# A gather buffer with two slots instead of three, refilled in quarters, in a graph network's edge stage

## Chip, cores and metric

One core of one Trainium2 chip. The metric is the device time of one execution in microseconds. The kernel before takes 7534.16 us, the median of 3 runs (7527.73 to 7536.69).

## What is computed

The reference runs three graph attention layers over 6250 nodes and 200000 edges (sorted by target), with 8 heads of 32 channels. Two of them have edge attributes; the third adds self loops and is followed by a feed-forward block. In each layer the core is:

```python
xp = (x @ W).reshape(-1, Hh, C)
alpha = leaky_relu(a_src[src] + a_dst[dst] + a_edge, 0.2)
m = segment_max(alpha, dst)
ex = exp(alpha - m[dst])
alpha = ex / (segment_sum(ex, dst) + 1e-16)
out = segment_sum(xp[src] * alpha[:, :, None], dst)
```

Each edge needs the row of its source node, so 200000 rows are gathered per layer.

## The kernel before

The program runs in phases: `setup`, `nodes_in`, `edges` three times (layers 0 to 2) and `nodes_out`. All of the change lies in `edges`.

The edges are cut into tiles of 128. Two tiles (J = 2) make a step, whose edges all point into one window of 128 target nodes; 8 steps (S), that is 16 tiles (G), make a macro step. A layer has 104 macro steps. For each macro step M:

- GpSimd gathers 16 tiles of rows from `htab` (in DRAM) into a slot of `gbuf`, one indirect DMA per tile (L713). `gbuf` has SLOTS slots of 16 tiles; M uses slot M % SLOTS. Ahead of the first gather GpSimd waits until the matmuls of macro step M - SLOTS have all been summed.
- TensorE computes the target and edge part of the logits (`logits`, L811 and L815).
- VectorE adds the source part out of the gathered rows (`add_sources`, L953), for which the whole batch of 16 must have landed.
- A chain between TensorE and VectorE finds the maximum of each segment: `turn_logits` (L834), `tile_maxima`, `move_ends` (L838), `carries`, `move_carries` (L842), `maxima`, `turn_maxima` (L847), `differences` (L1001). ScalarE takes the exponentials (L748, L750).
- VectorE multiplies the rows by the weights, four tiles at a time (`weigh`, L928, groups 0 to 3).
- TensorE scatters: each step multiplies its one-hot matrices with its two tiles of rows into a PSUM bank (`sums`, L828, which the trace shows as four matmuls a step) and increments `summed`. VectorE adds the bank to the accumulator (L939).

The order on each engine is written out by hand in its `body(M)`, which interleaves the scatter of macro step M with the chain for M+1. On TensorE: steps 0 and 1 of M; `turn_logits(M+1)`; the node projection L860 in some bodies; steps 2 and 3; `move_ends(M+1)`; steps 4 and 5; `move_carries(M+1)`; step 6; `turn_maxima(M+1)`; step 7; `logits(M+2)`. On VectorE: `weigh(M, 0)`, a rescale (L946), node work in some bodies, `add_sources(M+1)`, `weigh(M, 1)`, and then the additions, the maxima of M+1 and groups 2 and 3. Layers 0 and 1 handle a finished window of nodes between, 49 times in 104 bodies; in layer 1 that work on VectorE is long (a residual and a layer norm, from L1031 on). SyncE loads the other inputs of a macro step into double buffers.

GpSimd has no other work in the edge layers than the gathers.

Of the kernel before, what the change touches and what calls it, by code (L numbers as in the profile page):

```python
# [25 lines left out]
J = 2  # L26
S = G // J
# [8 lines left out]
PAD_BLOCK = -(-E // STEP) * J  # L36
NB = PAD_BLOCK + J
REC = 2 * P + 4
SLOTS = 3
BANKS = 4  # L40
NO_NODE = 1 << 14
FF = 4 * F
# [517 lines left out]
def edges(nc, sem, A, m, d, psum, l):  # L560
# [6 lines left out]
    tab_in = [sem(f"tab_in{b}" + n_) for b in range(2)]  # L567
    gathered = [sem(f"gathered{k}" + n_) for k in range(SLOTS)]
    (onehot_t_ready, onehot_ready, pre_ready, alpha_ready, turned, ends_ready, ends_t, carry_ready, carried, max_ready,
# [19 lines left out]
    with ExitStack() as ctx:  # L589
        def sb(name, shape, dt=F32):  # L590
            return ctx.enter_context(nc.sbuf_tensor(name + n_, shape, dt))
        gbuf = sb("gbuf", [P, SLOTS, G, W])
        onehot = sb("onehot", [P, 2, G, P])
# [41 lines left out]
        def windows_of(eng, M):  # L635
            _, w = nc.values_load_multi_w_load_instructions(m["of"][0:1, M * G:(M + 1) * G:J], engines=[eng],
                                                            min_val=0, max_val=WINDOWS)
            return w
# [7 lines left out]
        with nc.Block() as block:  # L646
            @block.sync
            def _(sp):
                def load_macro(M):
                    b = M % 2  # L650
                    if M >= 2:
                        sp.wait_ge(onehot_t_ready, M - 1)
                        sp.wait_ge(shift_ready, M - 1)
                    sp.dma_start(dl[:, b, :, :].rearrange("p t e -> p (t e)"),
                                 d["nd"][M * G:(M + 1) * G, :].rearrange("t e -> (t e)").partition_broadcast(P)
                                 ).then_inc(dl_in[b], 16)
                    if has_ea:
                        _, at = nc.values_load_multi_w_load_instructions(
                            m["of"][32:33, M * G:(M + 1) * G:J], engines=[ENG.SP], min_val=0, max_val=PAD_BLOCK)
                        if M >= 2:  # L660
                            sp.wait_ge(pre_ready, M - 1)
                        for s in range(S):
                            t = s * J
                            q = t % (G // 2) * ED
                            sp.dma_start(ea[q:q + J * ED, b, t // (G // 2), :],
                                         A["ea_b"][bass.ds(at[s], J), :, :].rearrange("j d e -> (j d) e")
                                         ).then_inc(ea_in[b], 16)
                    if M >= 2:
                        sp.wait_ge(max_ready, M - 1)
                    sp.dma_start(link[:, b, :], d["link"][M * G:(M + 1) * G, :, :].rearrange("t h e -> (t h) e")  # L670
                                 ).then_inc(link_in[b], 16)
                    if M >= 2:
                        sp.wait_ge(carry_ready, M - 1)
                    sp.dma_start(tab[:, b, :], d["tab"][M, :].partition_broadcast(H)).then_inc(tab_in[b], 16)
# [30 lines left out]
            @block.gpsimd  # L705
            def _(pool):
                for M in range(MACROS):
                    if M >= SLOTS:
                        pool.wait_ge(summed, (M - SLOTS + 1) * S)
                        pool.nop(nofuse=True)  # L710
                    for t in range(G):
                        at = M * G + t
                        pool.indirect_dma_start(  # L713
                            out=gbuf[:, M % SLOTS, t, 0:ROW], out_offset=None, in_=d["htab"][l],
                            in_offset=bass.IndirectOffsetOnAxis(ap=m["src_t"][:, at:at + 1], axis=0),
                        ).then_inc(gathered[M % SLOTS], 16)

# [685 lines left out]
```

## Time and profile before

| | |
|---|---|
| median of 3 runs | 7534.16 us |
| the profiled execution | 7530.53 us, span 7528.8 us |
| busy TensorE (matmul) | 5409.0 us, 72% of the span |
| busy VectorE | 4759.8 us, 63% |
| busy GpSimd | 4791.5 us, 64% |
| busy ScalarE | 3788.1 us, 50% |
| busy share of the DMA engines | 34.2% for the gathers, 12.9% for the rest |
| mean granted TensorE clock | 0.775 |

The three edge layers fill the span from about 246 to 7000 us. Busy shares are means over layers that have different limits, and GpSimd's row does not count the gaps between its instructions. The granted clock is given as a share of 2.4 GHz.

### The profile page before, as it was taken

To read this page: it belongs to the slowest core of one execution; us is meant where nothing else is said; L and a number is where in the kernel's file an instruction comes from. 1 tells how busy PE (TensorE), PEld (TensorE's weight loads), DVE (VectorE), ACT (ScalarE), POOL (GpSimd) and SP (SyncE) were. 2 spreads that over 40 slices of the span, in tenths; PEclk is the share of its full clock that TensorE was granted. 3 is DMA by queue.
4 is the path that set the end of the run, shared out by engine and by line. 5 is a ranking of instruction groups with operands and counts; after the bars stand their busy time and mean duration, and the time that the engine had idled before them with its cause. 6 is when DMAs were issued, how large, how long until landed. Compare 5 with 4: busy or idle time off the path is not lost. (4 is left out here: it accounts for less than half of the span.)

```text
span 7528.8 us, 129608 instructions
## 1 busy us (share of the span) xinstructions
PE 5409.0 (72%) x31185; PEld 3997.7 (53%) x31185; DVE 4759.8 (63%) x13320; ACT 3788.1 (50%) x7585; POOL 4791.5 (64%) x5058
## 2 busy tenths in 40 slices
PE   2677777777776667667767766667777777777777
PEld 2555555555554555555555555445555555555566
DVE  2366666666665676777676777656666666666555
ACT  0555555555554444444444444355555555555344
POOL 1577777777775666666666666477777777777000
PEclk7777878777777777777777777777777777778899
DMA  6455555555554544444445444344444444444211
GB/s 117 128 148 149 147 150 148 147 151 147 150 148 115 139 132 134 132 135 133 133 131 137 131 133 133 99 137 138 139 139 138 140 137 139 139 137 137 57 53 45
DMA packets 508697, 983.60 MB, mean 131 GB/s; under 512 B 131204, under 2 KB 305963, under 8 KB 507992
## 3 DMA queue, kind: packets, MB, share of 16 engines
q0 software_dynamic: 242336, 683.47, 34.2%
q1 hardware_dynamic: 265656, 291.85, 12.9%
q8 instruction: 306, 5.01, 0.3%
q14 instruction: 399, 3.27, 0.1%
HBM read 927.53 MB, written 47.28 MB: 129 GB/s over the span
## 5 line engine op out<-in xcount | busy, mean ns | idle before, releaser
L713 POOL DMA_INDIRECT gbuf_e<-htab,src_t x4992 | 4740.4, 950 | 2156.9 <-issue 1490.5
L828 PE MATMUL psum<-gbuf_e,onehot_e 128*128 128x264 f32 (+1 forms) x9984 | 3332.8, 484 | 273.4 <-DVE gbuf_e L928 265.0
L828 PEld LDWEIGHTS psum<-gbuf_e,onehot_e 128*128 128x128 f32 x9984 | 2227.3, 236 | 848.7 <-DVE gbuf_e L928 289.6
L928 DVE TENSOR_TENSOR gbuf_e<-gbuf_e,psum 128x1024 f32<-128x1024 f32 x1248 | 1513.7, 1213 | 1171.4 <-issue 1171.3
L728 ACT ACTIVATE onehot_e<-iota,nd_t 128x128 f32<-128x128 f32 x4992 | 1486.8, 387 | 1.0 <-PE psum L828 1.0
L748 ACT ACTIVATE psum<-dif_e 128x128 f32<-128x128 f32 x312 | 87.7, 281 | 2343.3 <-DVE dif_e L1001 2343.3
L939 DVE TENSOR_TENSOR acc<-acc,psum 128x264 f32 (+1 forms) x2496 | 1060.8, 425 | 225.9 <-DVE acc L939 193.6
L815 PE MATMUL psum<-a_dst,onehot_t_e 128*128 x14976 | 930.1, 175 | 373.8 <-issue 353.0
L815 PEld LDWEIGHTS psum<-a_dst,onehot_t_e 128*128 128x128 bf16 x14976 | 843.5, 108 | 530.6 <-issue 421.2
L740 ACT ACTIVATE onehot_t_e<-dl_e,pidx 128x2048 bf16<-128x2048 bf16 x312 | 621.0, 1990 | 273.9 <-DMA dl_e<-nd_dram 273.9
L811 PE MATMUL psum<-webd,ea_e 128*128 128x64 f32 x832 | 236.0, 379 | 676.6 <-issue 647.0
L732 ACT ACTIVATE onehot_e<-onehot_e 128x2048 f32<-128x2048 f32 x312 | 596.1, 1911 | 9.9
L742 ACT ACTIVATE onehot_t_e<-onehot_t_e 128x2048 bf16<-128x2048 bf16 x312 | 596.0, 1910 | 9.9
L811 PEld LDWEIGHTS psum<-webd,ea_e 128*128 128x128 f32 x832 | 176.4, 264 | 758.6 <-issue 758.6
L953 DVE TENSOR_TENSOR alpha_e<-psum,gbuf_e 128x128 f32<-128x128 f32 x312 | 116.0, 372 | 507.8 <-DMA gbuf_e<-htab,src_t 481.5
L834 PE MATMUL psum<-ident,alpha_e 128*128 128x128 f32 x312 | 126.1, 404 | 344.1 <-DVE alpha_e L955 343.8
L1177 POOL DMA_DIRECT2D out<-y_o x25 | 18.2, 728 | 539.9 <-DVE y_o L1353 539.9
L834 PEld LDWEIGHTS psum<-ident,alpha_e 128*128 128x128 f32 x312 | 61.3, 196 | 433.5 <-DVE alpha_e L955 417.8
L771 ACT ACTIVATE row_e<-psum 128x264 f32<-128x264 f32 x98 | 38.2, 390 | 471.4 <-PE psum L860 466.8
L847 PE MATMUL psum<-ident,mx_e 128*128 128x128 f32 x312 | 103.6, 332 | 149.3 <-DVE mx_e L992 149.3
L1249 PE MATMUL psum<-w_o,g_o 128*128 128x256 f32 x800 | 205.8, 416 | 0.0
L962 DVE TENSOR_TENSOR_SCAN fwd_e<-link_e,psum 128x128 f32<-128x128 f32 x312 | 129.8, 416 | 115.9 <-PE psum L834 114.7
(231 smaller groups left out, 4738.6 us busy)
## 6 DMA issues: line engine op xcount, KB each, us to landing
dl_e<-nd_dram SPq DMA_DIRECT2D x312, 512.0 KB
gbuf_e<-htab,src_t POOLq DMA_INDIRECT x4992
ea_e<-in_ea_b SPq DMA_DIRECT2D x1664, 16.0 KB
link_e<-link_dram SPq DMA_DIRECT2D x312, 64.5 KB
htab<-row_e SPq DMA_DIRECT2D x98, 132.0 KB, 2.5
link_dram<-link_s SPq DMA_DIRECT2D x13, 516.0 KB, 17.6
htab<-row_n SPq DMA_DIRECT2D x25, 264.0 KB
row_o<-htab SPq DMA_DIRECT2D x25, 264.0 KB
```

The costliest lines, as they stand in the source:

```text
L713: pool.indirect_dma_start(out=gbuf[:, M % SLOTS, t, 0:ROW], out_offset=None, in_=d["htab"][l], in_offset=bass.IndirectOffsetOnAxis(ap=m["s ...
L728: last = X.activation(onehot[:, M % 2, t, :], m["iota"][:, :], ACT.Abs, bias=m["nd_t"][:, at:at + 1])
L732: X.activation(onehot[:, M % 2, :, :], onehot[:, M % 2, :, :], ACT.Relu, bias=1.0, scale=-1.0).then_inc(onehot_ready, 1)
L740: ch.inc(X.activation(onehot_t[:, b, :, :], dl[:, b, :, :], ACT.Abs, bias=m["pidx"][:, 0:1]))
L742: X.activation(onehot_t[:, b, :, :], onehot_t[:, b, :, :], ACT.Relu, bias=1.0, scale=-1.0).then_inc(onehot_t_ready, 1)
L811: X.matmul(psA[:, c:c + G // 2 * H], ea[:, b, half, :], m["webd"][:, l, :, :].rearrange("p t h -> p (t h)"), start=True, stop=False)
L815: last = X.matmul(psA[:, t * H:(t + 1) * H], onehot_t[:, b, t, :], a3[:, bass.ds(w[t // J], 1), q, :].rearrange("p o h -> p (o h)"), start ...
L828: last = X.matmul(psM[:, step % BANKS, 0:W], onehot[:, M % 2, t + j, :], gbuf[:, M % SLOTS, t + j, :], start=j == 0, stop=j == J - 1)
L834: X.transpose(psT, alpha[:, :], m["ident"][:, :]).then_inc(turned, 1)
L928: V.tensor_tensor(rows, rows, exP[:, t, :].unsqueeze(3).to_broadcast([P, 4, H, C]), ALU.mult).then_inc(weighted, 1)
L939: V.tensor_tensor(acc_of(w[s]), acc_of(w[s]), psM[:, step % BANKS, 0:W], ALU.add).then_inc(added, 1)
L1249: last = X.matmul(psum[:, 4 + b, 0:F], v["g"][:, f, b * P:(b + 1) * P], v["w2"][:, f, :], start=f == 0, stop=f == FT - 1)
```

## The change

The buffer has two slots instead of three. The wait of GpSimd is cut in four: ahead of tiles 0, 4, 8 and 12 it waits for the scatter of the corresponding steps (the first 2, 4, 6 and 8) of macro step M - 2. Nothing else differs.

```diff
-SLOTS = 3
+SLOTS = 2
...
                 for M in range(MACROS):
-                    if M >= SLOTS:
-                        pool.wait_ge(summed, (M - SLOTS + 1) * S)
-                        pool.nop(nofuse=True)
                     for t in range(G):
                         at = M * G + t
+                        if M >= SLOTS and t % 4 == 0:
+                            pool.wait_ge(summed, (M - SLOTS) * S + (t + 4) // J)
+                            pool.nop(nofuse=True)
                         pool.indirect_dma_start(
                             out=gbuf[:, M % SLOTS, t, 0:ROW], out_offset=None, in_=d["htab"][l],
                             in_offset=bass.IndirectOffsetOnAxis(ap=m["src_t"][:, at:at + 1], axis=0),
```

## Rows read from the trace of the kernel before

**Rows 1.** The page's costliest groups: busy us, mean ns; idle before, and releaser.

```profile
L713 POOL DMA_INDIRECT gbuf_e<-htab,src_t x4992 | 4740.4, 950 | 2156.9 <-issue 1490.5
...
L953 DVE TENSOR_TENSOR alpha_e<-psum,gbuf_e 128x128 f32<-128x128 f32 x312 | 116.0, 372 | 507.8 <-DMA gbuf_e<-htab,src_t 481.5
```

**Rows 2.** Timeline, one body of layer 2: start us, length us, engine [idle before <-releaser].

```profile
5902.58 1.06 POOL L713 DMA_INDIRECT gbuf_e<-htab,src_t  x1 [0.30 <-issue]
...
5905.59 0.38 DVE L953 TENSOR_TENSOR alpha_e<-psum,gbuf_e 128x128 f32<-128x128 f32 x1 [2.77 <-DMA gbuf_e<-htab,src_t]
...
5907.48 2.10 PE L828 MATMUL psum<-gbuf_e,onehot_e 128*128 128x272 f32 x8 [0.50 <-DVE gbuf_e L928]
...
5915.05 1.08 PE L828 MATMUL psum<-gbuf_e,onehot_e 128*128 128x272 f32 x4
...
5922.92 3.96 PE L828 MATMUL psum<-gbuf_e,onehot_e 128*128 128x272 f32 x8
...
5925.59 0.38 DVE L953 TENSOR_TENSOR alpha_e<-psum,gbuf_e 128x128 f32<-128x128 f32 x1 [3.02 <-DMA gbuf_e<-htab,src_t]
```

**Rows 3.** Timeline of VectorE: the adds of macro steps 1 and 103, each layer.

```profile
288.13 0.37 DVE L953 TENSOR_TENSOR alpha_e<-psum,gbuf_e 128x128 f32<-128x128 f32 x1 [6.79 <-DMA gbuf_e<-htab,src_t]
...
2336.43 0.38 DVE L953 TENSOR_TENSOR alpha_e<-psum,gbuf_e 128x128 f32<-128x128 f32 x1 [0.37 <-DMA gbuf_e<-htab,src_t]
...
2416.70 0.38 DVE L953 TENSOR_TENSOR alpha_e<-psum,gbuf_e 128x128 f32<-128x128 f32 x1 [7.43 <-DMA gbuf_e<-htab,src_t]
...
4833.22 0.37 DVE L953 TENSOR_TENSOR alpha_e<-psum,gbuf_e 128x128 f32<-128x128 f32 x1
...
4924.02 0.36 DVE L953 TENSOR_TENSOR alpha_e<-psum,gbuf_e 128x128 f32<-128x128 f32 x1 [7.41 <-DMA gbuf_e<-htab,src_t]
...
6969.66 0.36 DVE L953 TENSOR_TENSOR alpha_e<-psum,gbuf_e 128x128 f32<-128x128 f32 x1 [5.10 <-DMA gbuf_e<-htab,src_t]
```

**Rows 4.** Timeline of layer 1, a body without and one with a projection.

```profile
3577.64 0.37 DVE L953 TENSOR_TENSOR alpha_e<-psum,gbuf_e 128x128 f32<-128x128 f32 x1
...
3578.39 0.47 PE L834 MATMUL psum<-ident,alpha_e 128*128 128x128 f32 x1 [6.37 <-DVE alpha_e L955]
...
3579.52 3.74 PE L828 MATMUL psum<-gbuf_e,onehot_e 128*128 128x264 f32 x8 [0.66 <-DVE gbuf_e L928]
...
3587.64 1.06 PE L828 MATMUL psum<-gbuf_e,onehot_e 128*128 128x264 f32 x4
...
3589.49 0.94 POOL L713 DMA_INDIRECT gbuf_e<-htab,src_t  x1 [7.19 <-PE psum L828]
...
3595.57 3.86 PE L828 MATMUL psum<-gbuf_e,onehot_e 128*128 128x264 f32 x8
3595.70 0.38 DVE L953 TENSOR_TENSOR alpha_e<-psum,gbuf_e 128x128 f32<-128x128 f32 x1 [0.73 <-issue]
...
3599.22 0.42 PE L834 MATMUL psum<-ident,alpha_e 128*128 128x128 f32 x1
...
3625.59 0.37 DVE L953 TENSOR_TENSOR alpha_e<-psum,gbuf_e 128x128 f32<-128x128 f32 x1
```

**Rows 5.** Timeline of VectorE in layer 0: two adds, with node work between.

```profile
408.89 0.38 DVE L953 TENSOR_TENSOR alpha_e<-psum,gbuf_e 128x128 f32<-128x128 f32 x1 [2.07 <-DMA gbuf_e<-htab,src_t]
...
430.49 0.36 DVE L953 TENSOR_TENSOR alpha_e<-psum,gbuf_e 128x128 f32<-128x128 f32 x1
```

**Rows 6.** Timeline of TensorE in the first body of layer 0.

```profile
288.89 0.33 PE L834 MATMUL psum<-ident,alpha_e 128*128 128x128 f32 x1 [2.94 <-DVE alpha_e L955]
290.02 3.89 PE L828 MATMUL psum<-gbuf_e,onehot_e 128*128 128x264 f32 x8 [0.80 <-DVE gbuf_e L928]
```

**Rows 7.** Windows of layer 2: us; PE, PEld, DVE, ACT, POOL busy; granted clock, DMA share, GB/s.

```profile
5907.75:5917.50 9.75, 7.08 (x31) 4.64 (x30) 8.70 (x27) 1.47 (x7) 7.51 (x8) 1.00 0.44 114
5918.00:5927.50 9.50, 7.49 (x58) 5.49 (x58) 3.44 (x6) 9.02 (x15) 7.27 (x8) 0.50 0.54 159
```

**Rows 8.** The projection's line: least, median and greatest ns of one matmul.

```profile
L860 PE MATMUL psum<-wx,h_t_e x392: 392/509/820, 370.2 to 4874.5; 128*128 128x272 f32 x196
```

## The prediction

> **What bounds the kernel now.** I read the page's costliest groups first, then single macro steps in order of time, then the same instruction over all three edge layers. Below, "the add" is L953, the first VectorE instruction that needs a gathered macro step; s0 to s7 are the eight scatter steps of a macro step (four L828 matmuls each), and offsets are counted from the add of the next macro step, which runs in the same body.
>
> GpSimd's gathers are the longest row: 4992 of 950 ns, plus an issue gap of 1490.5/4798 = 0.31 us each [rows 1]. So one gather costs 1.25 us, four 5.00, sixteen 20.0. The add sits idle for gathers 168 times of 312 [rows 1]. A body of layer 2 shows how tight this is: the last gather of a batch ends at 5902.58+1.06 = 5903.64, the add starts at 5905.59, so the landing takes 1.95 us, VectorE waited 2.77 us for it, and the next add follows after 20.00 us, again released by a gather [rows 2]. Take the wait away and VectorE would be ready after 17.0 us. Over the layers, add 1 to add 103 (102 intervals) take 2048.30, 2416.52 and 2045.64 us [rows 3]: 20.08, 23.69 and 20.06 us each. Layers 0 and 2 are bound by GpSimd. Layer 1 is not: its intervals alternate 18.06 and 29.89 [rows 4]; 54 of the 102 are below 23.2 us with a mean of 18.45, and 48 are near 29.6, where the node work on VectorE ends last. GpSimd there waits for the scatter (7.19 us in one case) and nobody waits for GpSimd. In layer 0 bodies with node work reach 21.6 us without waiting for a gather [rows 5].
>
> **What the change does to the order.** Nothing is removed or added but 3 waits with their nop per macro step. A wait already satisfied costs nothing that shows: the batches' first gathers, which have such a wait now, keep the ordinary gap. An unsatisfied one wakes GpSimd 0.79 us after the matmul's end (3587.64+1.06 to 3589.49) [rows 4]. What matters is what stands behind it: every later gather on GpSimd's queue.
>
> Now batch k+2 may refill only when body k has scattered its own tiles, quarter by quarter: quarter 1 after s1, quarter 2 after s3, quarter 3 after s5, quarter 4 after s7. In the code s0 and s1 come before anything of macro step k+1, but s2 stands behind the transpose L834 (needs the add of k+1) on TensorE, and behind the second weigh L928 on VectorE, which is queued after that add. The add of k+1 needs the whole batch k+1. So there is a closed loop: batch k+1 landed, add, s3, quarters 2 to 4 of batch k+2, landing, next add. With three slots this loop has a spare batch in it; with two it has none, and quarter 1 is all that GpSimd can do ahead.
>
> **The loop's length.** From the wake (s3 + 0.79) come twelve gathers, 12 x 1.25 - 0.31 = 14.69 us, and the landing, 1.95. The next add is at s3 + 17.43, where s3 is the offset of the end of s3 from the add. Its value is the one open size:
> - With TensorE at the upper clock: 5907.48+2.10-5905.59 = 3.99 us [rows 2], interval 21.42.
> - In the changed kernel TensorE finishes s1 21.29 us after the previous add (5922.92+3.96-5905.59) [rows 2], so at an interval near 23.2 it idles 1.9 us to the add and 0.75 us more to the transpose (3578.39-3577.64) [rows 4]. Two places of the trace show the steps after such a stop. In layer 0's first body the stop was 2.94 us and s2, s3 took 3.89 us, ending at 290.02+3.89-288.13 = 5.78 [rows 3, 6]. In layer 1, after 6.37 us, they took 3.74 and ended at 5.62 [rows 4]; 48 more bodies of layer 1 look like this.
>
> The granted clock is 1.00 in the busy stretch behind s2 and 0.50 from some 2 us after TensorE falls idle at the body's end through logits and s0, s1 [rows 7] (2.4 and 1.2 GHz). I take 5.75, near the first case because its stop is the nearest in length: interval 5.75+17.43 = 23.18, rounded to 23.2.
>
> Layer 0 has four projection matmuls (L860) between transpose and s2 in 48 bodies. Median 0.51 us [rows 8]: 0.75+0.42+4x0.51 = 3.2, then s2 and s3 take 2.1 to 3.9, so s3 is at 5.3 to 7.1. I take the middle, 6.2: 23.65 us.
>
> **Quarter 1 and the others.** Quarter 1 waits for s1: wake, sixteen gathers (19.69), landing, that is 21.29+0.79+19.69+1.95 = 43.72 us for two intervals, 21.86 each. That is under 23.2, so it costs some idle on GpSimd and no time; it has 2.7 us to spare per pair. Quarter 4 waits for s7, 10.54 after the add (5915.05+1.08): 10.54+0.79+4.69+1.95 = 17.97; never last. VectorE's own chains, 17.0 to 21.6 us, lie under 23.2 as well, so layers 0 and 2 run at the loop's pace throughout. In layer 1 the short intervals are raised to 23.2 and the long ones stay; they may give a little back, since their add now comes later than s1 and the transpose no longer waits behind s1 (in a projection body it starts at 3599.22-3595.70 = 3.52 us, against 0.75) [rows 4]. The gain lies between 0 and 2.8 us; I take 0.8, as the projection at the lower clock eats most.
>
> **Sum.**
> - Layer 0: 54 x 23.20 + 48 x 23.65 = 2388.0, less 2048.3: +339.7.
> - Layer 1: 54 x (23.20 - 18.45) = +256.5, less 48 x 0.8 = 38: +218.
> - Layer 2: 102 x 23.20 = 2366.4, less 2045.6: +320.8.
>
> In all +879 us on the profiled execution's 7530.5 (span 7528.8): 8409.5, say 8410. The median of the runs shown is 3.6 us above that execution, well inside the scatter. Setup, the input nodes and the output nodes don't use the buffer: 0. A smaller buffer moves addresses only: 0, with no row that bounds it otherwise.
>
> Weighed against the Trainium skill: the page "DMA: Bandwidth & Descriptors", section "Anatomy of one DMA — SWDGE (gpsimd) path", fits a GpSimd DMA as about 2.0 us plus bytes over 436 GB/s, by which a gather of 128 rows would land in 2.3 us (an estimate from that page). By it each loop would be 0.35 us longer and the sum some 80 us more; the trace's 1.95 us is what I use.
>
> **Rivals.**
> 1. *Only late waits decide, no loss.* A reader may expect that refilling close behind the scatter is enough, since s7 leads to 17.97 us and GpSimd needs 20.0. Then the time stays 7530. It holds if s3's release is early: below an offset of 20.0-17.43 = 2.6 us. Against it: the lowest of the offsets shown is 3.99, and s2 can't start before the second weigh. Chance 0.04. The Trainium skill's rule "Double-buffer for performance" ("Trainium Kernel Development and Optimization", section "Best Practices") speaks for this one: two buffers overlap DMA with compute. It would give the same 7530.
> 2. *TensorE keeps the upper clock over the stop.* Then s3 is at 3.99, and quarter 1's pair bound of 21.86 takes over; with a projection 0.75+0.42+4x0.39+2.1 = 4.8, interval 22.3. Layer 2 +184, layer 0 +203, layer 1 54 x (21.42-18.45) - 38 = +122: 8040. For it: in [rows 2] s2 and s3 ran fast after a 0.5 us stop. Against it: both bodies with a stop of 2.94 us or more. Chance 0.12.
> 3. *Quarter 1 decides too.* If s1 ends later than 46.4-22.43 = 23.97 us after the previous add (now 21.29, in layer 1 3595.57+3.86-3577.64 = 21.79 [rows 4]), the pair bound passes the loop; each further us costs 0.5 us an interval. At 25 us, +0.5 x 204: 8510. Chance 0.09.
>
> **Chances and range.** The forecast has 0.75. Its own ends: all of layer 1's give-back (-96), s3 at 5.62 (-27), the projection bodies at 5.3 (-43) give 8244; projection at 7.1 (+43), no give-back (+38) and 5.78 (+6) give 8497. A part of the bodies at the upper clock reaches lower, so the range is 8130 to 8500; it leaves out rival 1, most of 2 and some of 3. A measurement of this kernel tells about 0.2% from no change. Slower by more 0.96, within 0.03 and faster 0.01 (rival 1, whose loop has nothing that could gain more than noise).
>
> **What would show it.** GpSimd's busy time stays at 4740 us for L713 while its idle time put down to L828 rises from 382 to some 1350 us (3.8 an interval in layers 0 and 2: 0.8 at quarter 1, 3 at quarter 2, almost none at quarters 3 and 4; some 5.8 in layer 1). Nearly every add of layers 0 and 2 waits for a gather, some 6 us each in layer 2, and starts 1.95 us after the last gather. Adds of layers 0 and 2 are 23 to 24 us apart; the short intervals of layer 1 rise to 23. s2 and s3 take 3.7 to 3.9 us, at granted clock 0.50. If they take 2.1, rival 2 is right; if adds stay 20 us apart, rival 1. The prediction would be wrong if the landing time moved or if TensorE took the steps in another order than written.

## The result and the profile after

The changed kernel takes 8356.83 us, the median of 4 runs (8346.51 to 8366.95), against 7534.57 us before, measured beside it: the ratio is 1.109, 95% interval 1.107 to 1.111. The forecast was 8410, its range 8130 to 8500. The profiled execution took 8366.95 us (span 8365.2), 836.4 us more than the one before.

The page of the changed kernel, busy time of the engines and the rows that answer to [rows 1], with that of the transpose L834:

```profile
PE 5842.3 (70%) x31185; PEld 4222.0 (50%) x31185; DVE 4774.1 (57%) x13320; ACT 3787.3 (45%) x7585; POOL 4783.2 (57%) x5058
...
L713 POOL DMA_INDIRECT gbuf_e<-htab,src_t x4992 | 4732.0, 948 | 3000.1 <-issue 1417.3
...
L953 DVE TENSOR_TENSOR alpha_e<-psum,gbuf_e 128x128 f32<-128x128 f32 x312 | 115.7, 371 | 1287.0 <-DMA gbuf_e<-htab,src_t 1287.0
...
L834 PE MATMUL psum<-ident,alpha_e 128*128 128x128 f32 x312 | 137.8, 442 | 796.9 <-DVE alpha_e L955 796.9
```

GpSimd does the same work (4732.0 us against 4740.4) and idles 3000.1 instead of 2156.9 us. The add's wait for gathers has grown from 481.5 to 1287.0 us, and TensorE now stands still ahead of the transpose. Only TensorE's busy time rises, with the same matmuls: its mean granted clock is 0.710 instead of 0.775.

Who GpSimd waited for, from its waits (us in total, times, longest):

```profile
POOL gbuf_e L713 <- PE psum L828: 1303.5, 698, 7.1
```

It was 382.1 us before; the prediction had some 1350.

One body of layer 2 of the changed kernel in order of time, the counterpart of [rows 2]:

```profile
6572.24 0.37 DVE L953 TENSOR_TENSOR alpha_e<-psum,gbuf_e 128x128 f32<-128x128 f32 x1 [4.25 <-DMA gbuf_e<-htab,src_t]
6572.65 0.94 POOL L713 DMA_INDIRECT gbuf_e<-htab,src_t  x1 [2.35 <-PE psum L828]
6573.03 0.47 PE L834 MATMUL psum<-ident,alpha_e 128*128 128x128 f32 x1 [1.16 <-DVE alpha_e L955]
...
6574.16 3.51 PE L828 MATMUL psum<-gbuf_e,onehot_e 128*128 128x272 f32 x8 [0.66 <-DVE gbuf_e L928]
...
6578.45 0.94 POOL L713 DMA_INDIRECT gbuf_e<-htab,src_t  x1 [1.10 <-PE psum L828]
...
6590.02 3.96 PE L828 MATMUL psum<-gbuf_e,onehot_e 128*128 128x272 f32 x8
...
6592.21 0.95 POOL L713 DMA_INDIRECT gbuf_e<-htab,src_t  x1 [0.30 <-issue]
6594.77 0.94 POOL L713 DMA_INDIRECT gbuf_e<-htab,src_t  x1 [1.61 <-PE psum L828]
6595.16 0.37 DVE L953 TENSOR_TENSOR alpha_e<-psum,gbuf_e 128x128 f32<-128x128 f32 x1 [5.52 <-DMA gbuf_e<-htab,src_t]
```

This is the loop. Add at 6572.24; s2 and s3 take 3.51 us and end at 6577.67, 5.43 after the add; GpSimd wakes 0.78 later at 6578.45; twelve gathers end at 6593.16; the next add starts 2.00 later. Together 22.92 us. Quarter 1 of the next batch starts at 6594.77, 0.79 after s1 (6593.98). Nothing waits at quarters 3 and 4.

The granted clock of the same body, over s0 and s1 ahead of the add, over s2 and s3, and behind them (columns as in [rows 7]):

```profile
6567.91:6571.88 3.97, 3.96 (x8) 2.50 (x8) 0.09 (x1) 3.94 (x3) 1.89 (x2) 0.50 0.38 102
6573.00:6576.50 3.50, 2.81 (x6) 2.04 (x7) 3.46 (x7) 0.00 (x0) 2.58 (x4) 0.50 0.29 77
6574.16:6577.67 3.51, 3.51 (x10) 2.46 (x10) 3.22 (x8) 0.00 (x0) 2.58 (x3) 0.59 0.43 116
6578.00:6583.00 5.00, 4.57 (x21) 3.13 (x20) 4.58 (x16) 0.00 (x0) 3.63 (x4) 1.00 0.39 97
```

s0 and s1 run at 0.50 (1.2 GHz), and so do s2 and s3 but for their end (0.59 over the 3.51 us); s4 to s7 run at 1.00 (2.4 GHz). Over all bodies of layer 2 the mean granted clock is 0.50 for s0 and s1 and 0.54 for s2 and s3; in the kernel before it was 0.51 and 0.87. So the stop ahead of the transpose takes no upper clock away. TensorE comes into it at the lower one, and with the stop the rise to the upper one comes later, mostly at the end of s3 or behind it.

The adds of macro steps 1 and 103 in each layer, VectorE's timeline, against [rows 3]:

```profile
287.64 0.38 DVE L953 TENSOR_TENSOR alpha_e<-psum,gbuf_e 128x128 f32<-128x128 f32 x1 [6.78 <-DMA gbuf_e<-htab,src_t]
...
2648.49 0.38 DVE L953 TENSOR_TENSOR alpha_e<-psum,gbuf_e 128x128 f32<-128x128 f32 x1 [3.77 <-DMA gbuf_e<-htab,src_t]
...
2730.43 0.38 DVE L953 TENSOR_TENSOR alpha_e<-psum,gbuf_e 128x128 f32<-128x128 f32 x1 [7.42 <-DMA gbuf_e<-htab,src_t]
...
5344.62 0.37 DVE L953 TENSOR_TENSOR alpha_e<-psum,gbuf_e 128x128 f32<-128x128 f32 x1
...
5436.26 0.36 DVE L953 TENSOR_TENSOR alpha_e<-psum,gbuf_e 128x128 f32<-128x128 f32 x1 [7.41 <-DMA gbuf_e<-htab,src_t]
...
7804.17 0.36 DVE L953 TENSOR_TENSOR alpha_e<-psum,gbuf_e 128x128 f32<-128x128 f32 x1 [7.14 <-DMA gbuf_e<-htab,src_t]
```

| layer | 102 intervals before | after | difference | forecast |
|---|---|---|---|---|
| 0 | 2048.30 | 2360.85 (23.15 each) | +312.6 | +339.7 |
| 1 | 2416.52 | 2614.19 (25.63) | +197.7 | +218 |
| 2 | 2045.64 | 2367.91 (23.21) | +322.3 | +320.8 |

The three sum to 832.5 of the 836.4 us.

One stop of GpSimd stands in no sum of the prediction. Every seventh batch of the changed kernel (14 in each layer) has some 2.2 us ahead of its second gather, where the others have 0.30:

```profile
6364.10 0.95 POOL L713 DMA_INDIRECT gbuf_e<-htab,src_t  x1 [2.48 <-PE psum L828]
6367.30 0.94 POOL L713 DMA_INDIRECT gbuf_e<-htab,src_t  x1 [2.25 <-issue]
```

In layers 0 and 2 quarter 2 then finds its tiles already scattered, so in these batches quarter 1 sets the pace: their intervals are 23.62 us in layer 2 and 23.88 in layer 0, the others 23.15 and 23.03. The kernel before has no such stop in layers 0 and 2, and the kernels with an extra gather below have it in no layer. Its cause is open.

### The profile page after: what moved, and what is told of

It is laid out like the page before. It is cut to its first block and busy times, and to the rows that moved or that the text cites. A ratio compares the mean times of both kernels' runs of the same rounds, so it can differ in the third digit from the quotient of the medians.

```text
span 8365.2 us, 130529 instructions
## 1 busy us (share of the span) xinstructions
PE 5842.3 (70%) x31185; PEld 4222.0 (50%) x31185; DVE 4774.1 (57%) x13320; ACT 3787.3 (45%) x7585; POOL 4783.2 (57%) x5058
## 5 line engine op out<-in xcount | busy, mean ns | idle before, releaser
L713 POOL DMA_INDIRECT gbuf_e<-htab,src_t x4992 | 4732.0, 948 | 3000.1 <-issue 1417.3
L828 PE MATMUL psum<-gbuf_e,onehot_e 128*128 128x264 f32 (+1 forms) x9984 | 3685.1, 525 | 253.4 <-DVE gbuf_e L928 251.6
L828 PEld LDWEIGHTS psum<-gbuf_e,onehot_e 128*128 128x128 f32 x9984 | 2448.3, 259 | 887.0 <-DVE gbuf_e L928 229.8
L815 PE MATMUL psum<-a_dst,onehot_t_e 128*128 x14976 | 911.1, 175 | 372.8 <-issue 353.4
L953 DVE TENSOR_TENSOR alpha_e<-psum,gbuf_e 128x128 f32<-128x128 f32 x312 | 115.7, 371 | 1287.0 <-DMA gbuf_e<-htab,src_t 1287.0
L811 PE MATMUL psum<-webd,ea_e 128*128 128x64 f32 x832 | 259.6, 412 | 674.5 <-issue 645.8
L834 PE MATMUL psum<-ident,alpha_e 128*128 128x128 f32 x312 | 137.8, 442 | 796.9 <-DVE alpha_e L955 796.9
L811 PEld LDWEIGHTS psum<-webd,ea_e 128*128 128x128 f32 x832 | 195.3, 292 | 756.9 <-issue 756.9
L834 PEld LDWEIGHTS psum<-ident,alpha_e 128*128 128x128 f32 x312 | 53.7, 172 | 1024.4 <-DVE alpha_e L955 1024.4
L860 PE MATMUL psum<-wx,h_t_e 128*128 128x272 f32 x392 | 183.4, 618 | 0.9 <-ACT h_t_e L764 0.9
```

Source lines behind the costliest of these rows:

```text
L713: pool.indirect_dma_start(out=gbuf[:, M % SLOTS, t, 0:ROW], out_offset=None, in_=d["htab"][l], in_offset=bass.IndirectOffsetOnAxis(ap=m["s ...
L811: X.matmul(psA[:, c:c + G // 2 * H], ea[:, b, half, :], m["webd"][:, l, :, :].rearrange("p t h -> p (t h)"), start=True, stop=False)
L815: last = X.matmul(psA[:, t * H:(t + 1) * H], onehot_t[:, b, t, :], a3[:, bass.ds(w[t // J], 1), q, :].rearrange("p o h -> p (o h)"), start ...
L828: last = X.matmul(psM[:, step % BANKS, 0:W], onehot[:, M % 2, t + j, :], gbuf[:, M % SLOTS, t + j, :], start=j == 0, stop=j == J - 1)
L834: X.transpose(psT, alpha[:, :], m["ident"][:, :]).then_inc(turned, 1)
```

## The experiments

Each kernel is timed beside the kernel before; the last column is the mean time between adds in layers 0, 1 and 2, from each kernel's trace. The two kernels without a ratio ran once; their losses of 54% and 30% leave no doubt of the direction.

| kernel | us (runs) | ratio, 95% interval | us between adds |
|---|---|---|---|
| the change | 8356.8 (4) | 1.109, 1.107 to 1.111 | 23.15, 25.63, 23.21 |
| three slots, four waits | 7528.6 (11) | 1.000, 0.999 to 1.001 | 20.15, 23.69, 20.09 |
| two slots, one wait | 11593.9 (1) | | 34.17, 34.89, 34.63 |
| two slots, two waits | 9762.8 (1) | | 28.54, 28.67, 28.55 |
| two slots, eight waits | 7950.9 (4) | 1.056, 1.054 to 1.058 | 21.88, 24.60, 21.57 |
| steps 2, 3 ahead of the transpose | 8100.0 (4) | 1.077, 1.075 to 1.078 | 22.30, 25.13, 21.98 |
| both of these | 8033.2 (4) | 1.067, 1.065 to 1.068 | 22.10, 25.20, 21.51 |
| the stop filled | 8176.6 (4) | 1.087, 1.085 to 1.089 | 22.57, 25.24, 22.39 |
| extra gather in quarter 1 | 8366.8 (4) | 1.111, 1.109 to 1.113 | 23.18, 25.57, 23.23 |
| extra gather in quarter 4 | 8713.3 (4) | 1.157, 1.155 to 1.159 | 24.53, 26.43, 24.57 |
| before, 14 fills in layer 1 | 7524.9 (11) | 1.000, 0.999 to 1.001 | 20.07, 23.67, 20.06 |
| before, 40 fills in layer 1 | 7517.6 (11) | 0.9985, 0.9976 to 0.9994 | 20.13, 23.53, 20.09 |

**The waits alone.** The change with its third slot given back:

```diff
-SLOTS = 2
+SLOTS = 3
```

> Three slots, with the change's four waits a macro step. Theory (the loop through s3 sets the time, the waits themselves cost nothing): the batch that refills is one further ahead, every release comes before its gather, adds of layers 0 and 2 stay 20.0 to 20.1 us apart, 7534 us within 0.2%. Rival (the three added waits and their nops cost time on GpSimd, whatever the slots): 822 us lost in the change spread over 309 x 3 added waits would be 0.9 us each, and this kernel would take about 8350 us; any fraction of it shows as more than 20.08 us between adds.

No difference: four waits a macro step cost nothing while the tiles they wait for are scattered in time. The whole loss belongs to the missing slot.

**How many gathers stand behind the deciding release.** Two slots with one wait for the whole batch:

```diff
-                        if M >= SLOTS and t % 4 == 0:
-                            pool.wait_ge(summed, (M - SLOTS) * S + (t + 4) // J)
+                        if M >= SLOTS and t == 0:
+                            pool.wait_ge(summed, (M - SLOTS + 1) * S)
```

> Two slots, one wait per macro step, for all eight steps of macro step M-2. Theory (next add = release + wake 0.77 + the gathers still to come + landing 1.95): sixteen gathers (19.69 us) follow the end of s7, 11.5 to 12 us after the add, so 34.0 us between adds in layers 0 and 2 and about 34.3 in layer 1: 102 x 102.3 - 6511 = +3900 us, 11430 us. Rival (the loss of the change comes from having four waits): one wait instead of four is faster than 8357 us.

And in halves:

```diff
-                        if M >= SLOTS and t % 4 == 0:
-                            pool.wait_ge(summed, (M - SLOTS) * S + (t + 4) // J)
+                        if M >= SLOTS and t % 8 == 0:
+                            pool.wait_ge(summed, (M - SLOTS) * S + (t + 8) // J)
```

> Two slots, two waits per macro step: ahead of tile 0 for s3, ahead of tile 8 for s7. Theory: sixteen gathers follow the end of s3 (5.6 to 5.8 us after the add): 5.7 + 0.77 + 19.69 + 1.95 = 28.1 us between adds in layers 0 and 2 and in the short intervals of layer 1, the second half is not last (11.6 + 0.77 + 9.69 + 1.95 = 24.0). 102 x 84.4 - 6511 = +2100 us, 9630 us. Rival (the last wait decides): 24.0 us between adds, about 8600 us.

Both came within 2% of the loop's sum. GpSimd and VectorE in the kernel with one wait, layer 2:

```profile
9022.19 0.36 DVE L953 TENSOR_TENSOR alpha_e<-psum,gbuf_e 128x128 f32<-128x128 f32 x1 [16.05 <-DMA gbuf_e<-htab,src_t]
...
9034.72 0.95 POOL L713 DMA_INDIRECT gbuf_e<-htab,src_t  x1 [14.50 <-PE psum L828]
...
9056.39 0.36 DVE L953 TENSOR_TENSOR alpha_e<-psum,gbuf_e 128x128 f32<-128x128 f32 x1 [15.65 <-DMA gbuf_e<-htab,src_t]
```

GpSimd starts 12.53 us after the add, and 21.67 us later (sixteen gathers and a landing) the next add follows. In the halved kernel the wait for s7 is not last: 28.5 us between adds, not 24.0.

Eight waits, one for each pair of tiles:

```diff
-                        if M >= SLOTS and t % 4 == 0:
-                            pool.wait_ge(summed, (M - SLOTS) * S + (t + 4) // J)
+                        if M >= SLOTS and t % 2 == 0:
+                            pool.wait_ge(summed, (M - SLOTS) * S + (t + 2) // J)
```

> Two slots, eight waits per macro step, each for the one step whose two tiles follow. Theory: the wait that ends last is now that for s2, which ends about 3.8 us after the add at the lower clock, with twelve gathers to come: 3.8 + 17.4 = 21.2 us between adds, beside a bound of (20.2 + 22.4) / 2 = 21.3 from the wait for s0. Layer 0 +145, layer 1 +110, layer 2 +120: 7900 us. Rival (each unsatisfied or extra wait costs time of its own): eight waits take longer than four, over 8357 us.

Twice the waits, 406 us faster than the change: what costs is how long each gather is held back, not the wait. The forecast was 50 us too low.

**Where in the batch an extra gather lies.** A seventeenth gather per macro step, into a buffer that nothing reads, behind tile 2 in one kernel and behind tile 14 in the other:

```diff
+        spare = sb("spare", [P, SLOTS, ROW])
...
+                        if t == 2:
+                            pool.indirect_dma_start(
+                                out=spare[:, M % SLOTS, :], out_offset=None, in_=d["htab"][l],
+                                in_offset=bass.IndirectOffsetOnAxis(ap=m["src_t"][:, at:at + 1], axis=0),
+                            ).then_inc(gathered[M % SLOTS], 16)
...
-                    dve.wait_ge(gathered[k], 16 * G * (M // SLOTS + 1))
+                    dve.wait_ge(gathered[k], 16 * (G + 1) * (M // SLOTS + 1))
```

> The changed kernel with a seventeenth gather per macro step, of rows that nobody uses, into a buffer of its own, behind tile 2, that is in quarter 1. Theory: only the twelve gathers behind s3's release lie in the loop (5.66 + 0.77 + 14.69 + 1.95 = 23.07 us in layer 2); quarter 1 has spare time, and its bound over two intervals rises from 22.4 to (22.3 + 22.4 + 1.25) / 2 = 23.0, just short of the loop. Adds of layers 0 and 2 go 0.1 to 0.4 us further apart, and the time to 8370 to 8440 us. Rival (GpSimd's whole work per macro step sets the pace, wherever it lies): +1.25 us in each of 256 intervals, 8680 us.

> The same seventeenth gather, behind tile 14, that is in quarter 4. Theory: thirteen gathers follow s3's release, 24.3 us between adds in layers 0 and 2 and in the 52 short intervals of layer 1: 256 x 1.25 = +320 us less some of the slack of layer 0, 8630 to 8680 us. Rival (the wait for s7 or the batch as a whole decides, so that quarter 1 and quarter 4 cost the same): the same time as with the extra gather in quarter 1.

The adds 1 and 103 of layer 2, first with the gather in quarter 1:

```profile
5435.30 0.36 DVE L959 TENSOR_TENSOR alpha_e<-psum,gbuf_e 128x128 f32<-128x128 f32 x1 [8.61 <-DMA gbuf_e<-htab,src_t]
...
7804.48 0.36 DVE L959 TENSOR_TENSOR alpha_e<-psum,gbuf_e 128x128 f32<-128x128 f32 x1 [7.32 <-DMA gbuf_e<-htab,src_t]
```

and in quarter 4:

```profile
5661.09 0.36 DVE L959 TENSOR_TENSOR alpha_e<-psum,gbuf_e 128x128 f32<-128x128 f32 x1 [8.69 <-DMA gbuf_e<-htab,src_t]
...
8166.81 0.36 DVE L959 TENSOR_TENSOR alpha_e<-psum,gbuf_e 128x128 f32<-128x128 f32 x1 [8.96 <-DMA gbuf_e<-htab,src_t]
```

That is 2369.18 us against 2505.72, where the change has 2367.91. The same 1.25 us of GpSimd's time costs 0.01 us an interval ahead of s3's release and 1.35 us behind it. Both kernels lack the stop of every seventh batch; against the change's 23.15 us without these batches the two costs are 0.08 and 1.42 us. This is the sharpest of the tests: the loop runs through quarters 2 to 4 and not through quarter 1. The second kernel was some 35 us above the expectation's upper end; s3 was later too (5.77 us against 5.66 in layer 2).

**The order that closes the loop.** TensorE's steps 2 and 3 ahead of the transpose, and VectorE's second weigh ahead of the add:

```diff
-                    for s in range(S // 4 if live else 0):
+                    for s in range(S // 2 if live else 0):
                         sums(M, s)
                     if more:
                         turn_logits(M + 1)
                     if going is not None:
                         node_project(going)
-                    for s in range(S // 4, S // 2 if live else 0):
-                        sums(M, s)
...
                         rescale(M, w)
+                        weigh(M, 1)
...
-                    if live:
-                        weigh(M, 1)
                     adds(S // 8)
```

> The changed kernel with TensorE's steps 2 and 3 ahead of the transpose L834 and VectorE's second weigh ahead of the add, so that s3 no longer stands behind the add of the next macro step. Theory (the loop runs through that order): the release of quarter 2 leaves the loop, quarter 3's (s5) gives 7 to 8 + 12.4 = about 20 us, and the bound over two intervals from quarter 1 takes over, (21.3 to 22.2 + 22.4) / 2 = 21.9 to 22.3 us between adds; layers 0 and 2 +190 to +220 each, layer 1 +110: about 8000 to 8080 us. Rival (two slots cost 23.2 us an interval whatever the order, from the slot or from the waits): 8357 us.

The loop opens: in layers 0 and 2 GpSimd's first gather of quarter 2 now has the ordinary 0.30 us ahead of it on average (1.58 and 1.62 in the change), and all waiting is at quarter 1 (2.29 and 1.95). The adds move 1.2 us closer in layer 2. Time 8100, 20 us above the upper end of what was expected; layer 1 gained less, since its long intervals rose from 27.9 to 29.9 us.

Both helps together were the same change with the eight waits.

> Two slots with both helps: steps 2 and 3 ahead of the transpose, second weigh ahead of the add, and a wait per step instead of per quarter. Theory: s0 to s3 no longer stand behind the add, the loop through s4 gives under 20 us, and the bound over two intervals runs through s0, (19.4 to 20.3 + 22.4) / 2 = 20.9 to 21.4 us between adds, +1.0 us in each of 204 intervals and +2.4 us in the 54 short ones of layer 1: 7830 to 7900 us. Rival (reordering or more waits cost time of their own): not under the 7951 us of the per-step waits alone.

This expectation fell: 8033 us, slower than the eight waits alone (7951). Layer 2 gains 0.06 us an interval over them, layer 0 loses 0.2 and layer 1 loses 0.6, where the long intervals are 31.0 us against 27.7. The trace shows what was left out of the sum. In layer 2 s3 now ends 2.2 us after the add, so the transpose behind it starts 2.1 us after the add, against 0.79 with the eight waits alone, and the chain to the next release of quarter 1 is longer. s0 ends 21.2 us after the previous add in layer 0 and 20.1 in layer 2, against 20.2 and 19.8 with the eight waits alone; the expectation had 19.4 to 20.3. In layer 0 the order that helps GpSimd is thus paid on TensorE. That the longer long intervals of layer 1 have the same reason is not shown.

**The clock of s2 and s3.** Six transposes of no use in the stop ahead of the transpose, into columns of a bank that s2 overwrites elsewhere:

```diff
+                def keep_busy(M, n):
+                    step = M * S + S // 4
+                    pe.wait_ge(added, max(step - BANKS + 1, 0))
+                    for _ in range(n):
+                        X.transpose(psM[:, step % BANKS, 384:512], m["iota"][:, :], m["ident"][:, :])
...
+                    if live and more and M > 0:
+                        keep_busy(M, 6)
                     if more:
                         turn_logits(M + 1)
```

> The changed kernel with six more transposes (128x128, into unused columns of a free PSUM bank) between s1 and the transpose L834, where TensorE stands still; their results are used nowhere. Theory (the stop is what puts s2 and s3 at the granted clock 0.50): s3 ends 4.0 us after the add instead of 5.7, the two-interval bound of quarter 1 takes over at 21.9 us, and the time goes to 8040 to 8120 us. Rival (s2 and s3 are slow for another reason, their operands or VectorE): s3 stays at 5.7, and the time at 8357 us or some us more.

A body of layer 2 with the stop filled, and the granted clock over its s0 and s1 and over its s2 and s3:

```profile
6424.16 1.37 PE L836 MATMUL psum<-ident,iota 128*128 128x128 f32 x6
6425.38 0.36 DVE L961 TENSOR_TENSOR alpha_e<-psum,gbuf_e 128x128 f32<-128x128 f32 x1 [4.88 <-DMA gbuf_e<-htab,src_t]
6426.12 0.33 PE L840 MATMUL psum<-ident,alpha_e 128*128 128x128 f32 x1 [0.59 <-DVE alpha_e L963]
...
6427.25 2.10 PE L828 MATMUL psum<-gbuf_e,onehot_e 128*128 128x272 f32 x8 [0.80 <-DVE gbuf_e L936]
```

```profile
6420.40:6424.37 3.97, 3.97 (x11) 2.94 (x10) 0.10 (x1) 3.94 (x3) 2.46 (x3) 0.50 0.44 117
6427.25:6429.35 2.10, 2.10 (x10) 1.51 (x10) 2.06 (x6) 0.00 (x0) 1.49 (x3) 1.00 0.31 91
```

With 0.59 us of stop left s2 and s3 take 2.10 us at granted clock 1.00; in the change they took 3.51 at 0.59. s0 and s1 are at 0.50 in both. Over layer 2 s2 and s3 have a mean granted clock of 0.86 instead of 0.54, and s3 ends 4.44 us after the add on average (median 3.98) against 5.66. So the stop does set their clock: filled, it lets the upper clock come ahead of s2. It returned 180 of the 822 us, not the 240 to 320 expected: 22.39 us between adds, above both the loop (4.44 + 17.41 = 21.85) and the bound from quarter 1 (21.40 + 22.41 over two, 21.9). Here GpSimd waits at both quarters (1.79 and 0.85 us, 0.30 of each being the ordinary gap). Each interval takes the later of two bounds that vary, and so lies above the mean of either: quarter 2 finds its tiles already scattered in 70 of 102 batches of layer 2 and waits in the others. The later of the two bounds, taken batch by batch with the stop of every seventh batch in it, is 22.29 us on average, 0.10 under the measured 22.39.

The same fill in the kernel before, in the 49 bodies of layer 1 with a stop of 6.4 us, with 14 and then with 40 transposes:

```diff
+                    if l == 1 and begun is not None and live and more:
+                        keep_busy(M, 14)
```

> The kernel before with fourteen such transposes in the 49 bodies of layer 1 in which TensorE stands still for 6.4 us ahead of L834. Theory: s2 and s3 of these bodies run at the upper clock, s3 ends 4.0 instead of 5.6 us after the add, and layer 1, which is not bound by GpSimd, gains 0.7 to 1.7 us each: 35 to 80 us, 7455 to 7500 us. Rival (VectorE's chain sets these bodies, not s3): 7534 us within 0.2%.

> The kernel before with forty filling transposes instead of fourteen in the 49 bodies of layer 1 where TensorE stands still ahead of L834. Fourteen took 2.32 us and left a stop of 4.29 us, and s2 and s3 still took 3.88 us. Theory (the stop sets their clock, and s3 lies on layer 1's chain): forty fill some 5 to 6.5 us, s3 ends 4.0 us after the add, and each of the 49 bodies gains 0.5 to 1.5 us: 7450 to 7500 us. Rival: s3 gets faster but VectorE's work sets the body, 7525 us within 0.2%.

TensorE in such a body, with 14:

```profile
3564.51 2.32 PE L836 MATMUL psum<-ident,iota 128*128 128x128 f32 x14
3571.12 0.48 PE L840 MATMUL psum<-ident,alpha_e 128*128 128x128 f32 x1 [4.29 <-DVE alpha_e L963]
3572.25 3.88 PE L828 MATMUL psum<-gbuf_e,onehot_e 128*128 128x264 f32 x8 [0.65 <-DVE gbuf_e L936]
```

and with 40:

```profile
3561.90 5.26 PE L836 MATMUL psum<-ident,iota 128*128 128x128 f32 x40
3568.56 0.33 PE L840 MATMUL psum<-ident,alpha_e 128*128 128x128 f32 x1 [1.40 <-DVE alpha_e L963]
3569.68 3.42 PE L828 MATMUL psum<-gbuf_e,onehot_e 128*128 128x264 f32 x8 [0.80 <-DVE gbuf_e L936]
```

The first left too long a stop to test anything: no difference in clock or time. The second moved s3 from 5.69 to 5.32 us on average in the bodies without a projection, and layer 1's 102 intervals from 2416.5 to 2400.0. It is 0.15% faster than the kernel before (interval 0.06 to 0.24%), the only version that is, by 11 us where 25 to 75 were expected. The gain is small because s3 moved little: s2 and s3 had a mean granted clock of 0.63, against 0.55 in the kernel before. The 16.5 us that layer 1's intervals lost are most of the 55 x 0.37 = 20 us by which s3 came earlier, so s3 does lie on the chain of these bodies.

## Why the prediction was right, and where its sizes were off

- **The loop as the bound of layers 0 and 2**: shown, though not "throughout": in the 14 batches of each of them with the long stop at their second gather, quarter 1 set the pace. Reordering opens it, the extra gather costs only behind s3's release, and one, two, four and eight waits give 34.6, 28.6, 23.2 and 21.6 us in layer 2, where it had 34.0, 28.1, 23.2 and 21.2.
- **Twelve gathers, wake and landing, 17.43 us**: measured 17.5 in the body above and 17.56 on average in layer 2, but 17.81 in layer 0; the landing was 1.95 in layer 2 and 2.08 in layer 0 (medians).
- **s3 at 5.75 without a projection**: 5.66 on average in layer 2, 5.76 in layer 1, 5.38 in layer 0. In layer 0 TensorE gets back to the upper clock during s2 and s3 in part of the bodies.
- **s3 at 6.2 with a projection**: mis-sized, 5.28 in layer 0, which alone is worth 48 x 0.92 = 44 us. With the earlier s3 of the other bodies the loops of layer 0 would be some 63 us shorter than forecast; their rest, 17.81 instead of 17.43, took 39 of these back, and the layer came out 27 us lower. The step priced the projection as 2.04 us ahead of s2. A body of layer 0 of the changed kernel shows it beside the wait for the second weigh:

```profile
1255.48 0.38 DVE L953 TENSOR_TENSOR alpha_e<-psum,gbuf_e 128x128 f32<-128x128 f32 x1 [5.53 <-DMA gbuf_e<-htab,src_t]
1256.24 0.48 PE L834 MATMUL psum<-ident,alpha_e 128*128 128x128 f32 x1 [1.90 <-DVE alpha_e L955]
1256.51 2.02 PE L860 MATMUL psum<-wx,h_t_e 128*128 128x272 f32 x4
1258.32 2.32 PE L828 MATMUL psum<-gbuf_e,onehot_e 128*128 128x264 f32 x8
```

  It starts 0.27 us after the transpose's start, and s2 2.84 us after the add instead of 3.2. Without it s2 waits for the weigh to 1.9 anyway. And behind it s2 and s3 take 2.32 us here and 2.72 on average, against 3.50 in the bodies of layer 0 without it (mean granted clock 0.76 against 0.58): TensorE was busy with the projection meanwhile, and the upper clock came sooner. The four extra matmuls cost the loop nothing, since s3 ends at 5.28 us with them and at 5.38 without.
- **Layer 1's give-back of 0.8 us in each long interval**: mis-sized. The 50 long intervals are 27.9 us against 29.59, 1.7 less; the 52 short ones are 23.45, against 23.2. The choice between 0 and 2.8 was too low, and the trace shows by what. In layer 1's bodies with a projection s2 starts 2.80 us after the add on average instead of 5.13; s2 and s3 then take 2.63 us instead of 1.94, and s3 ends 1.65 us earlier, which fits the 1.7. Of the 2.8 us that the transpose could gain, the lower clock thus ate 1.1 and not 2.0.
- **Quarter 1 costs idle and no time**: right in the sum, as its extra gather shows. Its share was mis-sized: quarter 1 idles 1.85 us an interval and quarter 2 1.6 in layers 0 and 2, where 0.8 and 3 were forecast. s1 ends 22.07 and 22.32 us after the previous add on average, not 21.29, because the lower clock of s2 and s3 delays the chain to it: with the stop filled it is 21.40 in layer 2.
- **Rival 1** (late waits decide) fell: the halves, the reordering and the extra gathers all show s3's release to be the one that decides. The rule of the Trainium skill that was named beside it ("Trainium Kernel Development and Optimization", section "Best Practices": double-buffer to overlap DMA with compute) does not by itself keep the time here: with two slots it is 1.109 of the time with three. They overlap only as far as the order of use lets the refill start. **Rival 2** (the upper clock kept over the stop) fell on the trace. Its name misses too, since TensorE had no upper clock to keep: s0 and s1 are at 0.50, as [rows 7] had it. Brought about by filling the stop, the early s3 gave 8177 us, not 8040. **Rival 3** did not occur as put: s1 ended 23.80 us after the previous add at most, under 23.97. Where quarter 1 did decide, it was mostly by the stop in every seventh batch (14 of 14 such batches in layer 2, 14 of 19 in layer 0).
- **The landing**: the 1.95 us of the trace held in the changed kernel; the 2.3 us by the fit in the Trainium skill's page "DMA: Bandwidth & Descriptors", section "Anatomy of one DMA — SWDGE (gpsimd) path", are not what these runs show. From the gather's start on GpSimd it is 0.95 + 1.95 = 2.9 us.

## What to carry to other kernels

Count a buffer's slots along the order in which its consumer works: if the wait that frees a part stands behind an instruction that needs the next batch complete, the two close a loop, and its length is the gathers still to come, the wake and the landing, plus whatever runs between. Finer waits shorten that loop (34.6, 28.6, 23.2, 21.6 us here) but don't open it; a slot more does. Another order opens it too, and here moved part of the cost to TensorE. To find such a loop in a trace, ask of each release what had to happen before it, and put a known cost on either side of it.

## What the runs showed of the hardware

A satisfied wait with its nop on GpSimd cost nothing measurable (909 more of them, 101 macro steps x 3 waits x 3 layers; ratio 1.000). TensorE came into the stops ahead of the transpose (1.64 us on average in layer 2) at granted clock 0.50, and s2 and s3 behind them had 0.54 on average. With six transposes of 1.4 us in all in the stop they had 0.86. In a stop of 6.4 us 14 transposes (2.32 us) changed nothing (0.56 against 0.55), with 4.29 us of stop left behind them. Four extra matmuls in layer 0 were free: s2 and s3 took 2.72 us behind them and 3.50 without. In the two-slot kernels without an extra gather, GpSimd stood still for some 2.2 us ahead of the second gather of every seventh batch, where the kernel before has 0.30 in layers 0 and 2.
